# A decoder block on eight cores: other PSUM banks for the self attention's scores, the values' bias moved into the output bias, queries spread for the first pair first, keys copied from two queues

### What does this kernel compute?

```python
def _L0_attn_ref(x, w_attn, b_attn, w_proj, b_proj):        # 16 heads of 8, T = 256
    q, k, v = to_heads(split(x @ w_attn.T + b_attn))
    att = where(causal, einsum('bhid,bhjd->bhij', q, k) / sqrt(hd), -inf)
    S = relu(att[:, 0]); S[..., 0] = 0; S = S * (1 - eye(T))
    FF = cumsum(shift_rows_down(S), axis=1)
    att = att - FF[:, None]
    keep = (rank(where(causal, FF, inf)) < min(budget - 1, i + 1)) | eye(T)
    y = softmax(where(keep, att, -inf)) @ v
    return y @ w_proj.T + b_proj
def _L0_xattn_ref(Q, K, V, Wq, bq, Wk, bk, Wv, bv, Wo, bo): # 1601 context rows, 16 heads of 8
    q, k, v = proj(Q, Wq, bq), proj(K, Wk, bk), proj(V, Wv, bv)
    attn = softmax(einsum('bhqd,bhkd->bhqk', q, k) / sqrt(Dk), axis=-1)
    return einsum('bhqk,bhkd->bhqd', attn, v) @ Wo.T + bo
def _L0_ffn_ref(x, router_w, router_b, ...):                # 8 experts, the best 2, and 2 shared
    gates = softmax(top2_else_minus_inf(x @ router_w + router_b))
    return sum_e gates[e] * expert_e(x) + sum_shared expert(x)
x = x + _L0_attn_ref(_layernorm(x), ...)
x = x + _L0_xattn_ref(_layernorm(x), ctx_1024, ctx_1024, ...)
x = x + _L0_ffn_ref(_layernorm(x), ...)
```

### Which lines change?

The raw scores of the self attention move from the banks `p_sc` and `p_y` to `p_mx`, and the transposed scores the other way, which puts the raw products behind the last split of the keys; the first of the decay's three parts is joined to the dropped keys (`drop0`, on DVE), so that two identity products stand where three stood. The values of the cross attention are no longer biased on POOL: ACT copies them straight into `Vx`, and the bias, times the output weights, is added to the output bias once. The queries' terms are split in a packed tile and spread by ACT for the first pair, then for the rest. Three of the six key copies are issued on ACT's queue, and the rows in DRAM are padded. Seven sets instead of six stand ahead, with more warm products between, POOL's preparations move behind the first maximum, and the sums of the fifth pair begin one step later.

```diff
+RAW_GROUPS = ((0, (0, 1)), (0, (2, 3)), (1, (0, 1)), (1, (2,)), (1, (3,)))
+RAW_STEP = [i + 1 for i, (_, groups) in enumerate(RAW_GROUPS) for _ in groups]
...
-Q_PART = (0, 0, 0, 1, 1, 2)
-K_PART = (0, 1, 2, 0, 1, 0)
-TERMS = len(Q_PART)
 SLOTS = 8
-MAX_SLOT = TERMS
+Q_SLOTS = (range(0, 3), range(4, 6), range(6, 7))
+K_SLOTS = ((0, 0), (1, 1), (2, 2)), ((0, 4), (0, 6), (1, 5))
+TERMS = sum(map(len, K_SLOTS))
+MAX_SLOTS = (3, 7)
...
-SETS_AHEAD = SETS + 2
+SETS_AHEAD = SETS + 3
...
-        raw_bank = [p_s1, p_s0, p_y, p_w]
-        neg_bank = {0: [p_mx[:, 0], p_mx[:, 1]], 1: [p_s1, p_s0]}
-        late_bank = [p_mx[:, 2], p_mx[:, 3]]
-        ys_bank = [p_w, p_mx[:, 0], p_mx[:, 1], p_mx[:, 2]]
-        vx_bank = [p_mx[:, 3], p_mx[:, 2], p_mx[:, 3], p_s0]
+        raw_bank = [p_mx[:, i] for i in range(QUAD)]
+        neg_bank = {0: [p_w, p_y[:, :]], 1: [p_mx[:, 0], p_mx[:, 1]]}
+        late_bank = p_sc[:, 0:2]
+        ys_bank = [p_w, p_mx[:, 2], p_mx[:, 3], p_s1]
+        vx_bank = [p_mx[:, 1], p_mx[:, 0], p_mx[:, 1], p_s0]
+        turn_bank = p_mx[:, 3]
         stack_bank = [p_y, p_w, p_s1]
...
             for part in range(3):
                 sp.wait_ge(k_split, len(KHALVES) * (part + 1))
-                sp.dma_start(scr_k[part], k_part[:, part, :]).then_inc(k_written[part], 16)
+                sp.dma_start(scr_k[part, :, 0:S], k_part[:, part, :]).then_inc(k_written[part], 16)
...
-            for part in range(3):
+            for part, slot in K_SLOTS[0]:
                 sp.wait_ge(k_written[part], 16)
-                for term in range(TERMS):
-                    if K_PART[term] == part:
-                        sp.dma_start(Kx[term:P:SLOTS, :, 0:S],
-                                     scr_k[part].rearrange("(p r) n -> r p n", r=PAIR)).then_inc(k_stacked, 16)
+                sp.dma_start(Kx[slot:P:SLOTS, :, 0:S],
+                             scr_k[part, :, 0:S].rearrange("(p r) n -> r p n", r=PAIR)).then_inc(k_stacked, 16)
...
-            vx = Vx[:, 0:NC * VROW].rearrange("p (t h d) -> p t h d", t=NC, d=VH)
-            def add_values(n):
-                chunks = VGROUPS[n]
-                pool.wait_ge(vx_kept, n + 1)
-                rows = min(P, S - chunks[-1] * P)
-                m, c0 = len(chunks), chunks[0]
-                nc.gpsimd.tensor_tensor(vx[0:rows, c0:c0 + m, :, 0:D],
-                                        vx_raw[0:rows, c0:c0 + m, :].rearrange("p t (h d) -> p t h d", d=D),
-                                        rowb[0:rows, R_XV:R_XV + C].rearrange("p (h d) -> p h d", d=D).unsqueeze(
-                                            1).to_broadcast([rows, m, H, D]), ALU.add).then_inc(vx_ready, 1)
...
-            pool.wait_ge(q2_split, 3)
-            for n in range(len(VGROUPS)):
-                add_values(n)
-            pool.wait_ge(wo_ready, 1)
-            for i in range(2):
-                nc.gpsimd.tensor_scalar(w_late_c[:, i * C:(i + 1) * C], w_last_c[:], tile[i], None, ALU.mult).then_inc(late_ready, 1)
-            nc.gpsimd.tensor_copy(w_late_c[:, 2 * C:], col[:, DEN_MASK:DEN_MASK + 2]).then_inc(late_ready, 1)
-            pool.wait_ge(x1_ready, 1)
-            nc.gpsimd.tensor_tensor(x1b[:, 0], x1[:, 0], rowb[:, R_XO:R_XO + C], ALU.add).then_inc(x1b_ready, 1)
 
             for p in range(NP):
                 pool.wait_ge(xmax_joined, p + 1)
                 if p == 0:
 
                     pool.wait_ge(qx_made, len(STACKED))
-                high, low = (q2_terms[:, p * PAIR:(p + 1) * PAIR:D, MAX_SLOT + i] for i in range(2))
+                high, low = (q2_terms[:, p * PAIR:(p + 1) * PAIR:D, slot] for slot in MAX_SLOTS)
                 nc.gpsimd.tensor_copy(high, xmax[:, p % 2]).then_inc(xmax_step, 1)
                 pool.wait_ge(xmax_step, p + 1)
                 nc.gpsimd.tensor_tensor(low, xmax[:, p % 2], high, ALU.subtract).then_inc(xmax_ready, 1)
+                if p == 0:
+                    pool.wait_ge(x1_ready, 1)
+                    pool.wait_ge(bias_ready, 1)
+                    nc.gpsimd.tensor_tensor(x1b[:, 0], x1[:, 0], out_bias[:], ALU.add).then_inc(x1b_ready, 1)
+                    nc.gpsimd.tensor_copy(w_late_c[:, 2 * C:], col[:, DEN_MASK:DEN_MASK + 2]).then_inc(late_ready, 1)
                 if p in (1, 2):
                     i = p - 1
+                    pool.wait_ge(wo_ready, 1)
+                    nc.gpsimd.tensor_scalar(w_late_c[:, i * C:(i + 1) * C], w_last_c[:], tile[i], None,
+                                            ALU.mult).then_inc(late_ready, 1)
...
-            self_values()
...
-                for part in range(3):
-                    pe.matmul(bank, decay[:, part, t * P:(t + 1) * P], spread, start=(start and part == 0), stop=True,
+                for part in range(1, 3):
+                    pe.matmul(bank, decay[:, part, t * P:(t + 1) * P], spread, start=(start and part == 1), stop=True,
                               skip_group_check=True)
 
             def add_drop(bank, t):
+
                 spread = [ident_bf[:].unsqueeze(1).to_broadcast([P, 4, OWN]),
                           ident_bf[:, OWN - BLOCK:OWN].unsqueeze(1).to_broadcast([P, 8, BLOCK])][t]
-                pe.matmul(bank, drop[:, t * P:(t + 1) * P], spread, start=False, stop=True, skip_group_check=True)
+                pe.matmul(bank, drop0[:, t * P:(t + 1) * P], spread, start=False, stop=True, skip_group_check=True)
...
             cross_keys(0)
             cross_keys(1)
+            self_values()
             pe.wait_ge(ctx_in[1], 16)
             cross_keys(2)
             cross_keys(3)
             pe.wait_ge(consts_ready, 2)
             minus_part(0, 0)
+            pe.wait_ge(decay_ready, 1)
+            pe.wait_ge(q_kept, 1)
+            pe.wait_ge(nff_ready, 1)
+            pe.wait_ge(v_kept, 1)
+            less_decay(neg_bank[0][0], 0, True)
             minus_part(0, 1)
+            less_decay(neg_bank[0][1], 0, True)
+            minus_part(1, 0)
+            less_decay(late_bank[:, 0], 1, True)
+            minus_part(1, 1)
+            less_decay(late_bank[:, 1], 1, True)
             pe.wait_ge(heads_ready, 1)
-            pe.wait_ge(nff_ready, 1)
-            pe.wait_ge(q_kept, 1)
-            pe.wait_ge(v_kept, 1)
-            raw_scores(0, range(QUAD))
-            minus_part(1, 0)
-            minus_part(1, 1)
-
-            pe.wait_ge(decay_ready, 1)
             pe.wait_ge(k_split, len(KHALVES) * 2 + 1)
-            less_decay(neg_bank[0][0], 0, True)
-            less_decay(neg_bank[0][1], 0, True)
+            raw_scores(0, (0, 1))
             pe.wait_ge(k_split, len(KHALVES) * 3)
-            less_decay(late_bank[0], 1, True)
+            raw_scores(0, (2, 3))
             early_scores(0, (0, 2), False)
-            late_scores((1,), False)
-            late_scores((3,), True).then_inc(tiles_made, 1)
-            raw_scores(1, range(0, 2))
-            less_decay(late_bank[1], 1, False)
+            late_scores((1, 3), False).then_inc(tiles_made, 1)
+            pe.wait_ge(tiles_made, 1)
+            early_scores(0, (1, 3), False)
+            late_scores((0, 2), False).then_inc(tiles_made, 1)
+            raw_scores(1, (0, 1))
+            raw_scores(1, (2,))
...
             turn_minima(0)
-            pe.wait_ge(tiles_made, 1)
-            early_scores(0, (1, 3), False)
-            late_scores((0, 2), False).then_inc(tiles_made, 1)
+            pe.wait_ge(drop0_ready, 1)
+            add_drop(neg_bank[0][0], 0)
+            add_drop(neg_bank[0][1], 0)
             pe.wait_ge(smin_kept, 1)
-            raw_scores(1, range(2, 4))
-            pe.wait_ge(drop_ready, 1)
-            for bank in neg_bank[0]:
-                add_drop(bank, 0)
-            for bank in late_bank:
-                add_drop(bank, 1)
+            raw_scores(1, (3,))
+            add_drop(late_bank[:, 0], 1)
+            add_drop(late_bank[:, 1], 1)
             pe.wait_ge(tiles_made, 2)
             ready_scores(0)
...
             early_scores(1, (0, 2), True).then_inc(tiles_made, 1)
-            turn_minima(1)
             for bank in neg_bank[1]:
                 less_decay(bank, 0, False)
+            turn_minima(1)
             pe.wait_ge(tiles_made, 3)
...
+            pe.transpose(p_w[:, 0:P], rowb[:, R_XV:R_XV + C], ident[:]).then_inc(bv_turned, 1)
+            turn_sums(2)
             cross_values(0, slice(0, 1))
-            turn_sums(2)
             turn_sums(3).then_inc(ys_turned, 1)
-            cross_values(0, slice(1, 4))
+            cross_values(0, slice(1, 2))
+            pe.wait_ge(bv_ready, 1)
+            pe.wait_ge(late_in, 16)
+            pe.matmul(p_w[:, C:2 * C], bv_wide[:], w[:, W_XO:W_XO + C], start=True, stop=True).then_inc(bias_made, 1)
+            cross_values(0, slice(2, 3))
...
-                    mm = pe.matmul(p_mx[:, 2 * (idx % 2) + s, 0:PIECE], Qx[rows, p, :],
+                    mm = pe.matmul(p_mx[:, 2 - 2 * (idx % 2) + s, 0:PIECE], Qx[rows, p, :],
...
             stack_queries(0)
```

(130 more changed lines are left out.)

2 lines of the change are left out of this document (1 added, 1 removed).

### What does the profiler show before the change?

The page is one execution under the profiler, slowest core; times in us unless marked ns, Lnnn a source line. Parts: engine busy times, 40 slices in busy tenths (PEclk is TensorE's granted clock), DMA queues, the critical chain, the costliest instruction groups (busy, mean ns, idle before and its releaser), DMA issues.

```text
span 98.9 us, 2652 instructions; the slowest of 8 cores (96.7 to 98.9 us)
## 1 busy us (share of the span) xinstructions
PE 86.0 (87%) x1073; PEld 49.8 (50%) x1073; DVE 67.5 (68%) x181; ACT 51.8 (52%) x111; POOL 27.6 (28%) x60
## 2 busy tenths in 40 slices
PE   4987998599999999695589999999699989997990
PEld 1333744145546777231245656566455658764470
DVE  5471399999781646599688679899888901237851
ACT  5013139801064136530676489898688986521950
POOL 6159999920000002599030030010101010003000
PEclk9999999999999999999955599999999999999999
DMA  1979601788899997000000000000000000000000
GB/s 36 146 200 315 238 4 54 259 154 102 151 210 250 218 197 302 9 3 0 0 7 0 0 0 10 0 7 0 0 7 0 7 0 0 7 0 0 3 0 27
DMA packets 3292, 7.22 MB, mean 73 GB/s; under 512 B 464, under 2 KB 1488, under 8 KB 3280
## 3 DMA queue, kind: packets, MB, share of 16 engines
q1 hardware_dynamic: 3136, 7.05, 29.4%
q10 hardware_dynamic: 144, 0.01, 0.1%
HBM read 5.76 MB, written 1.30 MB: 71 GB/s over the span
## 4 chain that ended last, share of the span: by engine, by line
PE 61%; DVE 14%; ACT 8%; POOL 6%; issue 5%; DMA 4%; DVEq 0%; POOLq 0%
PE p_y L847 13%; PE p_sc L807 10%; PE p_mx L787 4%; DMA xin<-in_x 4%; ACT probs L1045 3%; POOL Vx L476 3%; PE p_sc L587 3%; PE p_mx L605 3%; DVE set_max L1235 3%; ACT k_part L968 2%; PE p_mx L858 2%; PE p_mx L595 2%; PE p_mx L546 2%; PE p_mx L576 2%; PE p_sc L605 1%
## 5 line engine op out<-in xcount | busy, mean ns | idle before, releaser
L1235 DVE TENSOR_REDUCE set_max<-p_mx 128x2 f32<-128x802 f32 x32 | 30.4, 989 | 4.8 <-PE p_mx L787 4.7
L1045 ACT ACTIVATE probs<-p_sc 128x512 f32<-128x512 f32 x48 | 26.1, 594 | 5.9 <-PE p_sc L807 5.3
L847 PE MATMUL p_y<-probs,Vx 128*32 128x128 f32 (+1 forms) x392 | 15.7, 288 | 0.8 <-DVE yT L1246 0.8
L807 PE MATMUL p_sc<-Qm,Kx 64*128 64x128 bf16 (+1 forms) x208 | 14.0, 230 | 2.5 <-ACT probs L1045 1.0
L847 PEld LDWEIGHTS p_y<-probs,Vx 128*32 128x32 f32 (+1 forms) x392 | 10.3, 116 | 5.8 <-ACT probs L1045 2.8
L787 PE MATMUL p_mx<-Kx,Qx 64*128 64x401 bf16 x64 | 12.1, 358 | 0.5 <-DVE Qx L1230 0.5
L807 PEld LDWEIGHTS p_sc<-Qm,Kx 64*128 64x128 bf16 (+1 forms) x208 | 7.6, 99 | 9.7 <-ACT probs L1045 5.2
L508 POOL CAST q_terms<-xmax 128x2 bf16<-128x2 f32 x8 | 1.5, 193 | 28.3 <-DVE xmax L1241 28.3
L526 PE MATMUL p_mx<-warm 128*128 128x512 bf16 x23 | 7.7, 477 | 1.4 <-DVE warm L1109 1.4
L968 ACT ACTIVATE k_part<-p_mx,col 128x1024 bf16<-128x1024 f32 (+1 forms) x6 | 5.3, 928 | 1.7 <-PE p_mx L546 1.3
L1031 ACT ACTIVATE Qm<-p_sc 128x128 bf16<-128x128 f32 x8 | 2.2, 278 | 5.8 <-PE p_sc L797 5.8
(11 more groups left out here) (237 smaller groups left out, 151.3 us busy)
## 6 DMA issues: line engine op xcount, KB each, us to landing
Kx<-scr_k SPq DMA_DIRECT2D x6, 400.2 KB, 10.4
scr_k<-k_part SPq DMA_DIRECT2D x3, 400.2 KB, 4.5
w<-in_w_all SPq DMA_DIRECT2D x1, 960.0 KB, 13.7
ctx_sb<-in_ctxT SPq DMA_DIRECT2D x1, 512.0 KB, 8.2
mask<-in_masks SPq DMA_DIRECT2D x1, 358.0 KB, 6.5
rowb<-in_row_bias SPq DMA_DIRECT2D x1, 324.0 KB, 8.8
ctx_sb<-in_ctxT SPq DMA_DIRECT2D x1, 288.5 KB, 8.5
w<-in_w_all SPq DMA_DIRECT2D x1, 196.0 KB, 7.4
```

Of the source, the lines that this page charges most:

```text
L807: return pe.matmul(sc_bank(unit(n, s))[0:keys, c0:c0 + OWN], Kx[rows, p, c * P:c * P + keys], Qm[rows, p, :], start=True, stop=True)
L847: mm = pe.matmul(y_bank[part][tile0:tile0 + VCOLS, y0 + q0:y0 + q0 + width], Vx[0:rows, v0:v0 + VCOLS], probs[0:rows, (2 * n + s) % PROBS, ...
L1045: nc.scalar.activation(probs[0:rows, e + s, 0:width], sc_bank(unit(n, s))[0:rows, 0:width], ACT.Exp).then_inc(bank_done, 1)
L1235: nc.vector.tensor_reduce(set_max[:, p % 2, :, u:u + 1], p_mx[:, 2 * (idx % 2):2 * (idx % 2) + 2, 0:PIECE], AX.X, ALU.max).then_inc(set_ta ...
```

### What were the times without the change?

| | us |
|---|---|
| median of 3 runs (100.56 to 108.87) | 100.92 |
| the profiled execution's own time | 100.73 |
| its span on the slowest core (cores 96.7 to 98.9) | 98.9 |

### What was expected?

Bounds: TensorE in the self attention, the queries' split on DVE, then GpSimd; in the loop DVE and TensorE nearly even. 1.2 + 0.8 - 0.6 + 2.2 + 0.8 = 4.4 us, less 0.4: 96.9 us from 100.9, range 94.8 to 99.3.

### What happened to the run time?

Change in run time: -2.8%.

The changed kernel is faster: the ratio to the kernel before is 0.9722, with a 95% interval from 0.9669 to 0.9775, which is 97.8 to 97.9 us where the kernel before takes 100.5 to 100.9.

A forecast was written before the change was run, and what follows sets the result against it.

The forecast's parts named there:

- The self attention's term: Self attention, 20 to 32 us, bound by TensorE: six fewer of eighteen identity products and filled earlier gaps, about 1.2 us gained.
- The clock's term: Loop: shorter idling and more warm products keep TensorE's clock, 96.7 us at 1.000 against 98.9 at 0.966, so 2.2 us gained.
- The queries' term: Queries before the first maximum: packed parts and a small first pair release it about 0.8 us sooner.
- The loss behind GpSimd's wait: Product after the first maximum: GpSimd's wait goes, but a seventh set and three warm products stand ahead, 0.6 us lost.
- The later sums: Loop, fifth pair: sums begun one step later wait about one reduction of DVE less, 0.8 us gained.
- The copies of the keys from two queues: Before the first maximum: must land in time; landing late could help eat the early gain, in the case ending about 101.5 us.

### Why was the prediction right in its direction, and which of its terms missed?

**The main cause is TensorE's clock at the start of the pairs.** In the kernel before, TensorE was busy only 1.52 of the four microseconds from 46 to 50 on the slowest core, and its granted clock then fell from 1.00 to 0.50 (from 2.4 to 1.2 GHz), for about 6.8 us on five of the eight profiled cores and for 3.4 us on two; over fourteen further executions 84 of 112 cores fell, 34 of them for the longer time. With nothing but seven warm products added there (products whose result is thrown away), no core of 40 fell at that place, and the kernel took 0.9848 of its time (0.9811 to 0.9886), 1.5 of the 2.8 us. Two executions of the unchanged kernel before in which no core fell for long took 98.95 and 98.97 us, the same as with those products. It is the long falls that cost: 1.6 to 2.2 us on a core, against 0.8 for a short one. The Trainium skill, page "TensorE: Matmul & The Clock Gate", section "What's actually happening", has the two levels and says that activity releases the throttle; the trace agrees on the levels and, at the pairs, in tendency, with 1.00 after 3.63 us busy of four and 0.50 after 1.52. It does not agree near 26 us, where a core of the changed kernel fell to 0.50 although TensorE had been busy 2.00 of the two microseconds before.

**What keeps the clock in the changed kernel is more than one thing.** Without its seven warm products 37 of 40 cores still kept it at the pairs; without them and with six sets ahead instead of seven, at least 11 of 48 fell. With nothing but GpSimd's additions of the values' bias left out of the kernel before, 11 of 32 cores fell instead of 44 of 56, and the kernel took 0.9842 of its time (0.9761 to 0.9922), as with the warm products; 0.24 us of that is an earlier start. Each of the three makes a fall rarer; the seven products by themselves suffice and are not needed.

**The self attention's term missed by most.** It was 1.2 us, for six identity products fewer and a better order; 0.29 us came (from the first query's copy to the turned rows' copy, 28.11 us before and 27.82 after). Putting the decay's first part back cost 0.57 us. So the changed banks and order, which were to add to the gain, cost 0.28 us. Of the six products the two of the second half were worth 0.43 us, in full. The four of the first half gave 0.34 us, since TensorE waits there for ScalarE's split of the keys in any case (0.59 us without them, 0.16 with them), and the subtraction on VectorE that replaces the six took 0.20 of it back. A product's price is its duration only where its engine has no wait to put it in.

**The clock's term was too large.** The prediction took 2.2 us, the difference between the slowest core at clock 0.966 (98.9 us) and the one core at 1.000 (96.7). On one core that is right: from the first to the last pair the loop takes 32.83 us with the fall and 30.63 without it. But the metric is the slowest core, and with the clock kept everywhere cores still spread from 95.9 to 97.2 us, so that the slowest went from 98.7 to 97.2: 1.5 us was to be had. The spread is there from the start; the same early instruction begins between 8.1 and 9.6 us on the cores of the kernel before.

**The queries' term was held back by warm products.** 0.8 us was forecast, 0.56 came (from the turned rows' copy to the first queries' copy, 3.89 us before and 3.33 after). With two in place of five warm products ahead of it, it was 2.80, and a core's span fell by 0.5 us, at the same clock. The split itself had become fast enough for 1.1 us.

**The loss behind GpSimd's wait was sized rightly, its source in part.** The first rows' product had waited 1.06 us for GpSimd, and the forecast counted 0.6 us of loss there against the earlier first maximum, since the seventh set waits for VectorE's reductions and three warm products follow. From the first queries to the first rows it takes 6.23 us before and 6.86 after, a loss of 0.63. The parts are 0.65 us back for GpSimd's wait (5.58 us without the additions), 0.64 lost to the seventh set and 0.64 to the warm products, as the changed kernel without them shows (6.22, and 5.58 with six sets). The wait was put down to 4.1 us of value additions; these had ended at 44.85 us, and at 45.79, when the maximum was ready, GpSimd was in the preparations that the additions had pushed back:

```profile
44.84 1.20 POOL L497 TENSOR_SCALAR w_late_c<-w_last_c,col 128x128 f32<-128x128 f32 x2
...
46.13 0.45 POOL L500 TENSOR_TENSOR x1b<-x,rowb 128x128 f32<-128x128 f32 x1
```

What was not seen is that the seventh set and the warm products, which cost this time, also help to keep the clock. Without the seven warm products a core at full clock was 0.48 us faster, and the kernel took 97.3 us instead of 97.8; with six sets as well a core was 0.86 us faster than in the changed kernel, but there a fall on one core made the kernel take 98.7. With seven sets ahead, the warm products are nearly a second insurance.

**The later sums were over-priced, and the loop's total came right by luck.** 0.8 us was forecast for the fifth pair's sums, and putting them back cost 0.48 us. The loop gained 0.90 us all the same, 30.63 to 29.73 at full clock: 0.26 more is the seventh set and 0.17 the warm products, as the kernels without them show, and the sum had nothing for either.

So the steps are 0.29 (self attention), 0.56 (queries), -0.63 (first rows) and 0.90 (loop), together 1.12 us on a core at full clock, as its span says too (96.7 to 95.55), and 1.5 for the clock: 2.6 of the 2.8 us measured, where the forecast had 4.0. The other 0.2 us lies within what the kernel before differs by from one series to the next. The forecast time of 96.9 us was 1 us too low, inside its range. The copies of the keys from two queues moved nothing that the chain shows: the first set waited for the queries both times.

### What carries over to other kernels?

Price a clock fall on the slowest core: compare it with the slowest of the cores that kept the clock, not with the luckiest. A short, thinly filled stretch ahead of a dense loop can cost more later than it costs itself; try filling it with a few products of no use, and then take them out one group at a time, since each of them stands in the way too. Before counting a removed product at its duration, look whether its engine or the one behind it waits for another one anyway. And compare two kernels by stretches from one instruction to another on the same core: here the cores began up to 1.6 us apart, which is more than most of the terms, while the stretches between agreed within 0.05 us.

### What did the runs show of the hardware?

- The clock fell although no wait of TensorE in the stretch was long: the longest on core 4 of the kernel before, from 44 us on, was 1.06 us. How busy TensorE was before does not settle it either: with 1.52 us of the four from 46 to 50 one core fell, and with 1.61 another core of the same kernel did not; in the kernel with six sets ahead and no seven warm products, one core fell at 47 us after 1.26 us busy of the two from 44 to 46, and another, with 0.84, did not. Such a count of busy time is a tendency and no rule.
- The halved clock ended by itself while TensorE was fully busy: on core 4 it was 0.50 from 50 to 56 us, 0.88 in the two after that, 1.00 from 58 us on. On the other cores of the kernel before that fell it lasted about as long, or half as long.
- The clock can fall while TensorE is fully busy. On 4 of 32 cores timed of the changed kernel the mean clock was 0.931 or 0.932; the profiled one of them fell from 25.7 us on, for 13.6 us, and its self attention took 33.65 us instead of 27.82. Its stretches around the fall:

```profile
24.00:26.00 2.00, 2.00 (x8) 0.91 (x8) 2.00 (x13) 0.27 (x1) 0.00 (x0) 0.92 1.13 253
26.00:28.00 2.00, 2.00 (x20) 1.39 (x20) 0.94 (x6) 0.74 (x2) 0.00 (x0) 0.50 0.95 251
```

Core 3, busy 2.00 us in each of the same two stretches and with the DMA engines as full (1.02 and 1.03), kept its clock. In 112 cores timed of the kernel before no mean clock was below 0.965. What sets off this fall stays open, and it is the first thing to look into: it costs a core 5.8 us, twice what the change brings.

- A fall holds up VectorE too. During it, VectorE was busy 4.47 us of the six from 50 to 56, against 5.77 on the core that kept its clock, though the two are nearly even in the loop.
